# One attention pass for two in a graph network: running maxima, weighed sums and chained states in one go

**Profile.** How to read it: one execution, slowest core, us unless ns; L and a number is a source line. 1 busy time by engine, 2 the same in 40 slices (tenths; PEclk the granted TensorE clock), 3 DMA queues, 4 the chain that set the end, 5 groups by cost and what they waited for, 6 DMA issues and landing times. The chain is left out here.

```text
span 14594.9 us, 251777 instructions
## 1 busy us (share of the span) xinstructions
PE 10543.8 (72%) x83205; PEld 8644.9 (59%) x83669; DVE 9621.0 (66%) x25526; ACT 3832.0 (26%) x9434; POOL 7635.3 (52%) x7609
## 2 busy tenths in 40 slices
PE   2665644478888838888872888787888788967777
PEld 2454533357777726777761666676776774445555
DVE  9702622279998749999764899777998776732221
ACT  1342100012223411221430333343333343323330
POOL 6774177746675535766552777303777000027770
PEclk7888855579997769999776999878999778978985
DMA  5998622254447734445666888635888431112232
GB/s 185 300 315 241 158 53 53 52 121 135 135 136 182 223 120 139 135 135 126 222 212 100 237 241 237 153 96 160 237 238 223 104 96 46 29 47 52 52 48 81
DMA packets 1920017, 2135.53 MB, mean 146 GB/s; under 512 B 298396, under 2 KB 1549361, under 8 KB 1918700
## 3 DMA queue, kind: packets, MB, share of 16 engines
q1 hardware_dynamic: 1553259, 1092.34, 27.7%
q0 software_dynamic: 365504, 1027.05, 25.2%
HBM read 1384.34 MB, written 737.56 MB: 145 GB/s over the span
## 5 line engine op out<-in xcount | busy, mean ns | idle before, releaser
L724 POOL DMA_INDIRECT l_score_gat<-pair_table,idx_d x1856 | 1902.8, 1025 | 1169.4 <-issue 434.4
L856 DVE TENSOR_TENSOR acc<-acc,bank 128x129 f32 (+2 forms) x3248 | 949.0, 292 | 2283.7 <-PE bank L843 1794.2
L724 POOL DMA_INDIRECT l_sum_gat<-l_hw,idx_s x928 | 908.5, 979 | 1921.7 <-DVEq L902 1636.1
L1239 PE MATMUL bank<-ident_bf,l_score_part 128*128 128x128 bf16 x22272 | 1645.7, 227 | 45.5 <-issue 20.4
L1239 PEld LDWEIGHTS bank<-ident_bf,l_score_part 128*128 128x128 bf16 x22272 | 1496.7, 102 | 261.5 <-issue 55.6
L724 POOL DMA_INDIRECT l_score_recv_gat<-pair_table,idx_d x928 | 973.5, 1049 | 1060.8 <-DVE attention_node_max L1080 716.7
L1161 DVE TENSOR_REDUCE l_score_most<-bank 128x4 f32<-128x512 f32 x1856 | 1261.8, 681 | 42.1 <-PE bank L1239 28.8
L724 POOL DMA_INDIRECT l_score_sent_gat<-pair_table,idx_s x928 | 965.6, 1041 | 572.6 <-issue 259.7
L724 POOL DMA_INDIRECT l_neigh_x<-y,idx_d x928 | 880.7, 949 | 301.1 <-issue 281.6
L843 PE MATMUL bank<-l_neigh_x,l_neigh_oh 128*128 128x129 f32 x1856 | 477.9, 438 | 764.6 <-issue 693.7
L619 POOL DMA_INDIRECT rows_by_dst<-edges_row,edges_pos_d x830 | 828.0, 998 | 267.0 <-issue 245.7
(11 more groups left out here) (475 smaller groups left out, 25900.9 us busy)
## 6 DMA issues: line engine op xcount, KB each, us to landing
values<-l_score_gat SPq DMA_DIRECT2D x464, 256.0 KB
l_weigh_value<-values SPq DMA_DIRECT2D x464, 256.0 KB
l_score_sent_edge<-rows_by_src SPq DMA_DIRECT2D x232, 512.0 KB, 4.5
l_score_recv_edge<-rows_by_dst SPq DMA_DIRECT2D x232, 512.0 KB, 4.5
rows_by_edge<-edges_row SPq DMA_DIRECT2D x166, 650.0 KB, 7.0
l_weigh_late_row<-rows_by_edge POOLq DMA_DIRECT2D x158, 650.0 KB
l_edges_x<-rows_by_dst SPq DMA_DIRECT2D x232, 264.0 KB, 3.3
values<-l_score_sent_edge SPq DMA_DIRECT2D x232, 256.0 KB
```

The costliest lines, as they stand in the source:

```text
L724: pool.indirect_dma_start(out=self.gat[u][:, c, 0:self.width], out_offset=None, in_=self.table, in_offset=bass.IndirectOffsetOnAxis(ap=sel ...
L856: kit.nc.vector.tensor_tensor(into, into, kit.bank[g.u][:, k * width:(k + 1) * width], ALU.add).then_inc(added[g.u], 1)
L1239: last = nc.tensor.matmul(b[:, o:o + P], line_of[:, c, h:h + 1].broadcast_to([P, P]), ident, start=False, stop=h == H - 1 and k2 == len(li ...
```

**Old kernel.**

- time, median of 3: 14598.09 us
- profiled execution: 14596.64 us, span 14594.9 us
- TensorE busy (matmul / weight load): 10543.8 us (72%) / 8644.9 us (59%)
- VectorE busy: 9621.0 us (66%)
- ScalarE busy: 3832.0 us (26%)
- GpSimd busy: 7635.3 us (52%)
- mean granted TensorE clock: 0.811 of full speed
- DMA: 2135.53 MB, mean 146 GB/s

**Computes.**

```python
# layer 1, twice
alpha = jnp.einsum('ehc,ehc->eh', q[tgt], k_j) / jnp.sqrt(jnp.float32(C))
amax = jax.ops.segment_max(alpha, tgt, num_segments=n)
ex = jnp.exp(alpha - amax[tgt])
denom = jax.ops.segment_sum(ex, tgt, num_segments=n)
msg = (v[src] + e) * (ex / denom[tgt])[..., None]
out = jax.ops.segment_sum(msg, tgt, num_segments=n).reshape(n, HID)
...
# layer 2, once by source and once by destination
h = jax.nn.leaky_relu(jnp.concatenate([q, k, ea], axis=-1) @ w1 + b1, 0.2)
logits = jnp.einsum('ehd,hd->eh', h.reshape(-1, N_HEADS, HEAD_DIM), w2)
m = jax.ops.segment_max(logits, index, num_segments=n_nodes)
e = jnp.exp(logits - m[index])
z = jax.ops.segment_sum(e, index, num_segments=n_nodes)
alpha = e / (z[index] + 1e-16)
out = jax.ops.segment_sum(alpha[..., None] * v, index, num_segments=n_nodes)
```

**Modification.**

`score_pass` and `weigh_pass` become one `attend_pass`. It keeps a running maximum over the units of a node tile (`gate` is minus BIG where a new tile begins), weighs each unit with the exponentials against that running maximum, and chains the sums: state = earlier state x exp(fall of the maximum) + this unit's sums. Each unit's state is stored to DRAM, and at the end of the pass SyncE loads the last state of each of the 49 node tiles into `acc`. The score lines are bf16 in one part instead of three (layer 1) or fp32 (layer 2); ScalarE copies them out of PSUM as bf16, and VectorE folds them by elementwise maxima. The nodes' own rows lie in DRAM in three bf16 parts (`OwnParts`, made in `enter_layer_1` and in the two mixes) and are loaded per unit by SyncE, the only engine left with register addresses. Layer 2 goes by destination first. The late scatters move out of the attention:

```diff
-LATE = {"comb": 8, "enter": 0, "l1_weigh": (84, 74)}
+LATE = {"edges": 50, "comb": 9, "enter": 16, "mix": (30, 61)}
```

```diff
+def attend_pass(kit, name, by_src, layer, table, own_rows, w2=None, records=False):
...
+    X = C + 2 if layer == 1 else C + 1
+    W = H * X
+    Q = D + H if layer == 1 else D
+    PER = 512 // (H * P)
+    CHUNKS = G // PER
...
+    FOLDS = 4 if layer == 1 else 5
...
+    lag_score, lag_line, lag_max, lag_weigh, lag_state = 1, 2, 3, 4, 5
...
+            def narrow(g):
...
+                v.tensor_copy(line_bf[g % 3][:, :, :], logit[g % LOGIT][:, :, :]).then_inc(cast, 1)
+
+            def fold_tiles(g):
+                x = lines[g % 2][:, :, :]
+                dve.wait_ge(copied, CHUNKS * (g + 1))
...
+                v.tensor_tensor(fold[0][:, :, :].rearrange("p (n h) e -> p n (h e)", n=SPAN), x[:, 0::2, :], x[:, 1::2, :], ALU.max).then_inc(folded, 1)
+
+            def fold_half(k):
+                def take(g):
+                    n = P >> k
...
+                    v.tensor_tensor(fold[k][:, :, :], fold[k - 1][:, :, 0:n], fold[k - 1][:, :, n:2 * n], ALU.max).then_inc(folded, 1)
...
+            def run_max(k):
+                def take(g):
+                    n = SPAN * g + k
...
+                    v.scalar_tensor_tensor(out=running[:, n + 1, :], in0=running[:, n, :], scalar=gate[:, n:n + 1], in1=unit_max[:, k, :],
+                                           op0=ALU.add, op1=ALU.max).then_inc(maxed, 1)
...
+            def subtract(g):
+                dve.wait_ge(spread, g + 1)
...
+            def add_state(k):
+                def take(g):
+                    n, u = SPAN * g + k, g % STATE
+                    before = state[u][:, k - 1, :] if k else state[(u - 1) % STATE][:, SPAN - 1, :]
+                    dve.wait_ge(summed, g + 1)
+                    dve.wait_ge(kept, g + 1)
...
+                    for h in range(H):
+                        last = v.scalar_tensor_tensor(out=state[u][:, k, h * X:(h + 1) * X], in0=before[:, h * X:(h + 1) * X],
+                                                      scalar=keep[g % 4][:, k, h:h + 1], in1=SUMS[:, k * W + h * X:k * W + (h + 1) * X],
+                                                      op0=ALU.mult, op1=ALU.add)
+                    last.then_inc(stated, 1)
...
+            m, s, t = lag_max, lag_score, lag_state
             if layer == 1:
...
+                in_step(GROUPS, (0, one_hot), (s, multiply), (s, take_term), (lag_weigh, subtract), (s, reduce), (lag_weigh, cap),
+                        (m, fold_tiles), (s, add_term), (t, add_state(0)), (s, narrow), (m, fold_half(1)), (lag_weigh, weigh), (m, fold_half(2)),
+                        (t, add_state(1)), (m, fold_rest), (m, run_max(0)), (m, run_max(1)), (m, narrow_max), (m, fall_of))
             else:
...
+                in_step(GROUPS, (0, one_hot), (s, sum_z), (lag_weigh, subtract), (s, leak), (m, fold_tiles), (lag_weigh, cap), (t, add_state(0)), (s, times_w2),
+                        (m, fold_half(1)), (s, reduce), (t, add_state(1)), (m, fold_half(2)), (s, narrow), (0, join_edge), (lag_weigh, weigh),
+                        (m, fold_half(3)), (m, fold_rest), (m, run_max(0)), (m, run_max(1)), (m, narrow_max), (m, fall_of))
...
         @block.tensor
...
+            in_step(GROUPS, (0, turn), (lag_weigh, spread_max), *((lag_line, line(q)) for q in range(CHUNKS)), (0, spread_own), (lag_weigh, sums))
...
         @block.scalar
...
+            def make_mask(g):
+                act.wait_ge(one_hot_in, g + 1)
...
+                nc.scalar.activation(mask[g % MASK][:, :, :], oh[g % OH][:, :, :], ACT.Copy, bias=-BIG, scale=BIG).then_inc(masked, 1)
...
+            copies = [(lag_line, copy_lines(q)) for q in range(CHUNKS)]
+            in_step(GROUPS, (0, make_mask), copies[0], (lag_weigh, raise_), (0, take_turned), *copies[1:], (lag_max, keep_of))
...
+            for t in range(0, NT, 8):
...
+                for k, unit in enumerate(units):
+                    sp.dma_start(kit.acc[:, t + k, 0:W], states[bass.ds(unit, 1), :, 0:W].rearrange("o p w -> p (o w)")).then_inc(sums_in, 16)
+            sp.wait_ge(sums_in, 16 * NT)
```

More of the change, by code:

```diff
@@ L50 @@
 HEADS1, HEADS2 = 4, 2
-BIG = 1.0e30
+BIG = 2.0 ** 100
+CAP = 60.0
 EPS = 1e-5
@@ L134, in __init__ @@
         self.x_b2 = dram("x_b2", (NT * P, D))
+        self.states = dram("states", (UNITS + 1, P, ACCW))
         self.dram = dram
@@ L290, in order_edges @@
         begun = ph.sb("begun", [P, UNITS])
+        tile_all = ph.sb("tile_all", [P, UNITS])
+        some = ph.sb("some", [1, NT])
         w_edge = ph.sb("w_edge", [P, 2 * D])
@@ L893, in sum_pass @@
         block = ph.block()
+        if rows is not None:
+            kit.late.attach(ph, block, LATE["edges"])
         @block.vector
@@ new lines, with __init__, split, store @@
+class OwnParts:
+    def __init__(self, kit, ph, width, rows):
+        self.kit, self.width, self.rows = kit, width, rows
+        self.row = [ph.sb(f"own_row{u}", [P, G, width]) for u in range(2)]
+        self.part = [ph.sb(f"own_part{u}", [P, G, 3, width], BF16) for u in range(2)]
+        self.split_step = ph.sem("own_split")
+        self.stored = [ph.sem(f"own_stored{u}") for u in range(2)]
+    def split(self, dve, g):
+        v, u, m = self.kit.nc.vector, g % 2, BUNCH[g][1]
+        row, part = self.row[u][:, 0:m, :], self.part[u]
+        if g >= 2:
+            dve.wait_ge(self.stored[u], 16 * (g // 2))
+        for k in range(3):
+            v.tensor_copy(part[:, 0:m, k, :], row).then_inc(self.split_step, 1)
+            dve.wait_ge(self.split_step, 5 * g + 2 * k + 1)
+            if k < 2:
+                v.tensor_tensor(row, row, part[:, 0:m, k, :], ALU.subtract).then_inc(self.split_step, 1)
+                dve.wait_ge(self.split_step, 5 * g + 2 * k + 2)
+    def store(self, sp, g):
+        u = g % 2
+        t, m = BUNCH[g]
+        sp.wait_ge(self.split_step, 5 * (g + 1))
+        sp.dma_start(tiles_of_rows(self.rows, t, m), self.part[u][:, 0:m, :, :].rearrange("p c k f -> p c (k f)")).then_inc(self.stored[u], 16)
+    def stored_all(self, sp):
+        for u in range(2):
+            sp.wait_ge(self.stored[u], 16 * len(range(u, len(BUNCH), 2)))
@@ new lines, in attend_pass, with ring, landed, after @@
+def attend_pass(kit, name, by_src, layer, table, own_rows, w2=None, records=False):
+    nc, v = kit.nc, kit.nc.vector
+    rec, sorted_rows, index = (kit.rec_s, kit.rows_s, kit.idx_s) if by_src else (kit.rec_d, kit.rows_d, kit.idx_d)
+    tab, gate, last_unit = (kit.tile_s, kit.gate_s, kit.last_s) if by_src else (kit.tile_d, kit.gate_d, kit.last_d)
+    H = HEADS1 if layer == 1 else HEADS2
+    C = D // H
+    X = C + 2 if layer == 1 else C + 1
[3 more added lines that the diff above has]
+    CHUNKS = G // PER
+    PARTS = 2 if layer == 1 else 1
+    FOLDS = 4 if layer == 1 else 5
+    first_col = 0 if by_src else DROW - 2 * D
+    OH, OHT, MASK, ROWS, GAT, LOGIT, OWN, STATE = 6, 6, 4, 7, 3, 6, 4, 4
+    states = kit.states
+    lag_score, lag_line, lag_max, lag_weigh, lag_state = 1, 2, 3, 4, 5
+    with Phase(kit, name) as ph:
+        def ring(n, what, shape, dt=F32):
+            return [ph.sb(f"{what}{u}", shape, dt) for u in range(n)]
+        oh = ring(OH, "oh", [P, G, P])
+        oht = ring(OHT, "oht", [P, G, P], BF16)
+        mask = ring(MASK, "mask", [P, G, P], BF16)
+        rows = ring(ROWS, "rows", [P, G, 2 * D])
+        if layer == 2:
+            gat = ring(GAT, "gat", [P, G, 2 * D])
+        own = ring(OWN, "own", [P, SPAN, 3, Q], BF16)
+        prod = ring(2, "prod", [P, G, D])
+        term = ring(2, "term", [P, G, H])
+        logit = ring(LOGIT, "logit", [P, G, H])
+        line_bf = ring(3, "line_bf", [P, G, H], BF16)
+        lines = ring(2, "lines", [P, G, H * P], BF16)
+        fold = [ph.sb(f"fold{k}", [P, SPAN * H, P >> k], BF16) for k in range(FOLDS - 1)]
+        unit_max = ph.sb("unit_max", [P, SPAN, H])
+        running = ph.sb("running", [P, UNITS + 1, H])
+        max_bf = ring(3, "max_bf", [P, SPAN, H], BF16)
+        fall = ring(2, "fall", [P, SPAN, H])
+        keep = ring(4, "keep", [P, SPAN, H])
+        below = ring(2, "below", [P, G, H])
+        w = ring(2, "w", [P, G, W])
+        state = ring(STATE, "state", [P, SPAN, W])
+        none = ph.sb("none", [P, W])
+        ready, none_out = ph.sem("ready"), ph.sem("none_out")
+        one_hot_in, masked, turned, oht_in, owned = (ph.sem(n) for n in ("one_hot_in", "masked", "turned", "oht_in", "owned"))
+        multiplied, termed, reduced, scored, cast = (ph.sem(n) for n in ("multiplied", "termed", "reduced", "scored", "cast"))
+        summed_z, leaked = ph.sem("summed_z"), ph.sem("leaked")
+        lined, copied, folded, maxed, max_in, fallen, kept = (ph.sem(n) for n in ("lined", "copied", "folded", "maxed", "max_in", "fallen", "kept"))
+        spread, less, capped, raised, weighed, summed, stated = (ph.sem(n) for n in ("spread", "less", "capped", "raised", "weighed", "summed", "stated"))
```

(172 more changed lines are left out.)

455 lines of the change are left out of this document (151 added, 304 removed).

**Effect.** Slower: a run takes 0.74% more time than it did.

The kernel after takes 14706.0 us (median of 4 runs, 14702.72 to 14708.85) against 14599.36 us before: ratio 1.0074, 95% interval 1.0056 to 1.0091. It is slower by 0.7%, where I had forecast 14110 us.

The account below looks back on a forecast made before the run. The prediction took VectorE to bound the score passes. Its terms, -870 - 180 - 300 + 100 (state loads, less a second pass's start) + 770 = -480 us, led from 14599.36 to 14110 us, 8 in 10 between 13600 and 14650.

Parts of the forecast that it names:

- The late scatters lose their cover: Edge pass, enter and both mixes: scatters no longer hidden behind the attention expose about 770 us.
- A group of layer 1 takes 7.0 us: Layer 1 attention: one pass takes 7.0 us a group where two passes took 8.9.
- 870 + 300 us are saved: 870 us from shorter layer 1 groups, 300 from two stretches where only late scatters ran behind a weigh pass.
- The widest fold at half of the fp32 price: VectorE's widest bf16 fold: taken at half the 1.22 us of a 1024-wide addition.
- A group of layer 2 takes 7.9 us: Layer 2 attention: one pass takes 7.9 us a group where two took 8.3, saving 180 us.
- the wait of the subtract for mask, turn and spread: VectorE's subtract waits behind a new one-hot; with the chained small steps this adds about 0.7 us.
- The strongest way to the other side: Attention steps wait across engines at halved TensorE clock: groups of 7.9 and 8.5 us, 14820 us; slower had chance 0.15.

**Why the prediction was wrong.**

The main cause of the measured outcome: the one pass of layer 1 gained 969 us, and this was given back, 855 us of it in the edge pass, the entry and the two mixes, where the late scatters (GpSimd's scattering of the rows sorted by source) now stand without cover, and 237 us in layer 2. There VectorE's subtract of the maxima waited 0.84 us a group, because in TensorE's queue the spreading of those maxima stands behind the turn of the newest group's mask. Each of the two costs decides the sign: with the spreading put ahead of that turn, and nothing else changed, the kernel took 14122.41 us, 3.4% less than before, although the scatters stayed where they were; with the scatters put beside the gathers of layer 1's attention, and the old order, it took 14393.32 us, 1.5% less; with both, 13940.7 us.

Point by point:

- *The late scatters lose their cover, 770 us.* Right in mechanism and nearly in size (the terms given add up to 760). The four stages lost 159.4 + 57.7 + 113.9 + 523.9 = 855 us, of which some 730 are scatters (an estimate, from the stages' times with the scatters taken out). In the second mix GpSimd worked alone for 485 us. The others, some 120 us, are mostly a term that the forecast put at nothing: the entry and the mixes now split the nodes' own rows into three parts, 33 to 34 us of VectorE in each. Put beside the gathers, the scatters gave back 708 us in these stages, but the two passes grew by 388 us, since GpSimd had nothing free left.
- *A group of layer 1 takes 7.0 us, 6.3 of VectorE's work and 0.7 of waiting, and 870 + 300 us are saved.* It took 7.34 us, and 969 us were saved. The work was 6.74 us a group (337.75 us over 50.1 groups), the idle time 0.60 us. So the work is the term that was too small. The forecast gave its sum alone and no price for the small steps; the state additions took 248 ns each (eight a group), the running maxima 224 and the falls 220, where the 4-element maxima of the kernel before took 163. How the missing 0.44 us divides among the steps was not taken apart. By shape in the kernel before, then the falls in the kernel after:

```profile
L1178 DVE TENSOR_TENSOR attention_node_max<-attention_node_max,l_score_most_of 128x4 f32 x928 | 150.9, 163 | 73.2 <-issue 3.7 <-DVE attention_node_max L1178 3.1
```
```profile
L1244 DVE SCALAR_TENSOR_TENSOR l_attend_fall<-l_attend_running,gate_d 128x4 f32<-128x4 f32 x928 | 165.4, 220 | 1.7 <-issue 1.3
```

- *The widest fold at half of the fp32 price.* Nearly: 685 ns for 1024 bf16 elements, 1221 for the fp32 addition of the same width. The Trainium skill, "VectorE: DVE Perf Modes", section "The perf-mode tier table", gives a two-input bf16 operation in SBUF twice the rate of fp32; the trace agrees in what more elements cost: 266 ns from 512 to 1024 in bf16 (419 to 685), about 540 in fp32 (684 to 1221, the 684 a two-input operation of another kind).
- *A group of layer 2 takes 7.9 us, 7.3 of work and about 0.7 of waiting, and 180 us are saved.* This is the step that failed most. It took 8.81 us, and 237 us were lost. The work was 7.75 us (323.48 us over 41.75 groups) and the idle time 1.07 us, so work and wait were too small by 0.45 and 0.37 us (the two terms make 8.0, so 0.1 more was lost in rounding). I had named the wait of the subtract for mask, turn and spread, and gave both layers one number for all waiting. The subtract's part was 0.43 us in layer 1 and 0.84 us in layer 2, where VectorE has only one 0.69 us step between the new one-hot and the subtract, and TensorE's granted clock was 0.56 against 0.97. Four more products a group on TensorE in layer 2, which raised that clock to 0.78, took 0.13 us a group off it; the spreading put first left 0.04 us.
- *The strongest way to the other side, groups of 7.9 and 8.5 us and 14820 us,* was steps that wait on one another at a halved clock. Half of it happened: layer 2 had the clock of 0.56 and 8.81 us, layer 1 kept 0.97 and 7.34 us. I had not taken it as the likeliest case.

In all, 0.34 us over 464 groups of layer 1 (158 us), 0.91 us over 464 groups of layer 2 (422 us) and 85 us in the four stages make 665 us; the miss was 596 us. The other 69 us went the other way, in the starts and ends of passes and in roundings of the forecast, and were not taken apart. By kind, VectorE's work was put too small by some 413 us over both layers, more than the wait: the idle time was put 172 us too small in layer 2 and 46 us too large in layer 1. That the kernel with the spreading first took 14122 us, near the forecast of 14110, is therefore luck: its groups took 6.8 and 8.0 us with next to no wait and more work than I had put.

**What to carry to other kernels.**

In a pipeline in which each engine takes its steps in the order written, write each queue so that a step whose operands have been ready since the last round comes before a step that needs what this round only begins to make; here that one exchange was worth 584 us of 14706. When two passes become one, ask what ran beside the pass that goes: GpSimd's late scatters were covered, but for two tails, as long as there was a pass without gathers. Work that is to fill an engine's idle time has to be priced as it runs there, beside the other work, not as it ran alone: a scatter of zeros took 1.25 us alone, and GpSimd's instructions took 1.34 to 1.38 us each where scatters stood between gathers.

**What the runs showed of the hardware.**

- VectorE's small three-operand steps with a per-partition scalar (state additions, running maxima, falls) took 220 to 248 ns for 4 to 34 elements in layer 1, where the two-operand maxima of the kernel before took 163 ns for 4. No run separates what the scalar costs in this.
- TensorE was busy 62% of a stretch of layer 1 with a granted clock of 0.97, and 64% of one of layer 2 with 0.56. So the share alone did not tell the clock here. Four more products a group in layer 2 raised it to 0.78. The Trainium skill, "TensorE: Matmul & The Clock Gate", section "Part 1: The HAM clock gate", says that the throttled state is the default and that activity releases it; the trace agrees in that more products raised the clock.
- A gather on GpSimd took 0.945 us in a stretch of layer 1 where it had time to wait, and 1.105 us where scatters stood between the gathers and the queue never paused. The scatters need not be the cause: in layer 2, with no scatter beside it and time to wait, a gather of the kernel after took 1.115 us.
